# One audio-tower block on one core: new step orders for three engines and the DMA queue, new PSUM banks for eight steps

**Profiler page.** One profiled execution on the slowest core, in us unless ns is written; L12 is line 12 of the kernel. 1 busy time (PEld: TensorE's weight loads), 2 busy tenths in 40 slices (PEclk: granted clock), 3 DMA queues, 4 the chain that ended last, 5 costly groups with the idle time before them and its releaser, 6 DMA issues.

```text
span 1405.9 us, 28980 instructions
## 1 busy us (share of the span) xinstructions
PE 1340.6 (95%) x11692; PEld 623.7 (44%) x11692; DVE 1066.0 (76%) x2428; ACT 876.3 (62%) x1192; POOL 423.0 (30%) x795
## 2 busy tenths in 40 slices
PE   5679999999999999999999999999999999999995
PEld 4334444444444444444444444444444444444432
DVE  5368777788787788878778887777888777787753
ACT  2346666666766666666666666666667666665653
POOL 3222323233322323332332333233233323221113
PEclk9789999999999999999999999999999999999998
DMA  4000000000000000000000000000000000000000
GB/s 93 6 9 10 6 9 13 14 13 14 12 7 9 13 14 13 14 7 12 9 14 13 13 13 6 13 9 13 13 13 14 6 9 13 13 5 6 5 5 8
DMA packets 40750, 17.67 MB, mean 13 GB/s; under 512 B 34726, under 2 KB 40102, under 8 KB 40552
## 3 DMA queue, kind: packets, MB, share of 16 engines
q1 hardware_dynamic: 39928, 14.74, 4.2%
q10 hardware_dynamic: 688, 1.07, 0.4%
HBM read 10.72 MB, written 4.06 MB: 11 GB/s over the span
## 4 chain that ended last, share of the span: by engine, by line
PE 70%; DVE 25%; ACT 2%; issue 1%; DMA 1%; POOL 0%; ACTq 0%; SPq 0%; POOLq 0%; DVEq 0%
DVE mx L617 15%; PE psum L864 14%; PE psum L914 13%; PE psum L854 12%; PE psum L925 8%; PE psum L947 4%; PE psum L875 4%; DVE sn L640 3%; PE psum L830 3%; PE psum L959 3%; PE psum L1031 2%; PE psum L887 2%; PE psum L1013 1%; PE psum L937 1%; PE psum L824 1%
## 5 line engine op out<-in xcount | busy, mean ns | idle before, releaser
L617 DVE TENSOR_REDUCE mx<-psum 128x4 f32<-128x992 f32 x256 | 295.1, 1181 | 70.1 <-PE psum L887 70.0
L328 POOL TENSOR_TENSOR tanh<-kq 128x28 f32<-128x28 f32 (+8 forms) x283 | 133.6, 472 | 599.7 <-PE psum L959 588.5
L360 ACT ACTIVATE prob<-psum 124x992 f32<-124x992 f32 x256 | 254.2, 1007 | 53.1 <-PE psum L864 52.1
L347 ACT ACTIVATE hid<-psum 128x992 f32<-128x992 f32 x256 | 248.3, 996 | 36.8 <-PE psum L854 35.0
L864 PE MATMUL psum<-g,nst 64*124 64x496 f32 x1024 | 261.1, 599 | 6.2 <-DMA g<-mneg 3.3
L854 PE MATMUL psum<-n2st,w 64*128 64x496 f32 x1024 | 259.5, 606 | 5.4 <-DVE mx L617 2.5
L914 PE MATMUL psum<-hid,w 128*64 128x496 f32 x1024 | 238.7, 588 | 2.3 <-ACT hid L347 2.1
L925 PE MATMUL psum<-prob,nn 124*64 124x496 f32 x1024 | 232.5, 585 | 0.4 <-DVE cen L559 0.4
L311 POOL TENSOR_TENSOR yw<-yw 124x512 f32<-124x512 f32 x64 | 86.5, 1351 | 364.3 <-DVE yw L606 364.3
L366 ACT ACTIVATE ut<-psum 128x496 f32<-128x496 f32 x128 | 74.7, 584 | 160.5 <-PE psum L925 160.0
L354 ACT ACTIVATE yt<-psum,b 128x496 f32<-128x496 f32 x128 | 85.5, 668 | 72.3 <-PE psum L914 72.3
(11 more groups left out here) (116 smaller groups left out, 1608.5 us busy)
## 6 DMA issues: line engine op xcount, KB each, us to landing
xt<-in_xT SPq DMA_DIRECT2D x32, 128.0 KB, 2.1
xin<-in_x SPq DMA_DIRECT2D x32, 128.0 KB, 3.3
out<-res SPq DMA_DIRECT2D x32, 124.0 KB
const<-in_const SPq DMA_DIRECT2D x1, 524.0 KB, 6.0
hid<-in_W1T ACTq DMA_DIRECT2D x1, 512.0 KB, 8.0
w<-in_W2T SPq DMA_DIRECT2D x1, 512.0 KB
g<-mneg SPq DMA_DIRECT2D x32, 15.5 KB
den<-ut SPq DMA_DIRECT2D x32, 15.5 KB
```

Source lines behind the costliest of these rows:

```text
L328: last = nc.gpsimd.tensor_tensor(t[:, :, 0:r + 1], q[:, :, 0:r + 1], k[:, 0:rows, r:r + 1].broadcast_to([128, rows, r + 1]), ALU.add)
L347: nc.scalar.activation(hid[:, e % 4, :, :], banks_of(f"l1_{e}")[:, :, 0:PAIR], ACT.Relu).then_inc(drained[f"l1_{e}"], 1)
L360: nc.scalar.activation(prob[0:HALF, i % 4, :].rearrange("p (k n) -> p k n", k=2), banks_of(f"s{i}")[0:HALF, :, 0:PAIR], ACT.Exp).then_inc( ...
L617: V.tensor_reduce(to[:, :, 2 * four:2 * four + 2, b], banks_of(f"mx{i}")[:, :, 0:PAIR].rearrange("p r (k s) -> p r k s", k=2), AX.X, ALU.m ...
```

**Timings so far.**

| what | before |
|---|---|
| time, median of 3 | 1407.36 us |
| profiled execution: its own time, span | 1407.83 us, 1405.9 us |
| TensorE matmul busy | 1340.6 us (95%) |
| VectorE busy | 1066.0 us (76%) |
| ScalarE busy | 876.3 us (62%) |
| GpSimd busy | 423.0 us (30%) |
| granted TensorE clock | 0.986 of full |

**Computes.**

```python
def reference(x, ...):
    h = tok(x)                      # windows of 9 tokens: 256 -> 248 tokens
    h = h + attn(layernorm(h))      # 8 heads of 64 channels, over 248 tokens
    return h + ffn(layernorm(h))    # 8 experts, the best 2 by a gate

def tok(x):
    score = einsum('nwsu,u->nws', tanh(qry[:, :, None, :] + key + b), v)
    return einsum('nwsc,nws->nwc', x_win, softmax(score, axis=2))

def attn(v):
    q, k, val = heads(v @ WQ), heads(v @ WK), heads(v @ WV)
    A = softmax(einsum('bshc,bthc->bsth', q, k) * SCALE, axis=2)
    return merge(einsum('bsth,bthc->bshc', A, val)) @ Wout + bout

def ffn(x):
    top, idx = top_k(x @ Wg.T + bg, 2)
    combine = sum(softmax(top)[..., None] * one_hot(idx, 8), axis=-2)
    return sum(combine[..., e:e+1] * (relu(x @ W1[e].T + b1[e]) @ W2[e].T + b2[e])
               for e in range(8))
```

**Patch.** The lists that give each engine its order are rewritten. Every step stays, with the same instructions. On TensorE the list begins three steps earlier (`l1_3`, `s0` and `gate` move from its end to its start with a lag one higher, which leaves their place in the cycle as it was); `av0` goes ahead of `l2_1`, and `nst` ahead of `l1_7` and `l1_6`. Eight steps get another first bank: `agg`, `op`, `av0`, `sc`, `l2_3`, `scn`, `et`, `mt`. On ScalarE `scores_exp` 3 goes ahead of `relu` 2, `expert_out` 1 ahead of `attn_sums` 0, `norm1_cols` ahead of two relus, and `window_exp` goes from ahead of `gate_exp` to the end of the turn, behind `expert_out` 3 and 2. On VectorE `residual` goes ahead of `norm1`, `gate_ranks` behind it, and `gate_weights` goes from behind `window_weights` to behind `softmax_shift`; `window_out` and `normalise` 1 only pass the turn's border. On the DMA queue of SyncE the issues of a turn get another order. Every wait is worked out anew from these lists.

```diff
--- before.py
+++ after.py
@@ -30,15 +30,15 @@
 
 
 PE_STEPS = [
-    ("agg", 2, 3, 1), ("rb1", 4, 0, 2), ("rb0", 4, 4, 2), ("kq", 0, 6, 2), ("s2", 3, 2, 2), ("s1", 3, 0, 2),
-    ("hn", 2, 4, 2), ("s3", 3, 6, 2), ("l1_2", 5, 2, 2), ("op", 4, 4, 1), ("l2_1", 5, 0, 1), ("av0", 3, 5, 1),
-    ("av1", 3, 7, 1), ("h2n", 4, 4, 2), ("l1_7", 5, 2, 2), ("l1_6", 5, 4, 2), ("nst", 2, 0, 2), ("l1_4", 5, 6, 2),
-    ("s4", 3, 2, 2), ("g1", 2, 4, 2), ("g0", 2, 6, 2), ("s7", 3, 0, 2), ("mx7", 2, 2, 2), ("sc", 1, 4, 1),
-    ("s5", 3, 6, 2), ("mx6", 2, 0, 2), ("mx1", 2, 4, 2), ("l2_3", 5, 3, 1), ("scn", 1, 7, 1), ("l2_2", 5, 0, 1),
-    ("av2", 3, 2, 1), ("mx0", 2, 0, 2), ("n2st", 4, 6, 2), ("s6", 3, 4, 2), ("mx5", 2, 2, 2), ("l1_1", 4, 6, 2),
-    ("mx4", 2, 0, 2), ("et", 1, 5, 1), ("l1_0", 4, 2, 2), ("mx3", 2, 6, 2), ("mx2", 2, 0, 2), ("av3", 3, 5, 1),
-    ("rp", 1, 4, 1), ("yn0", 5, 0, 2), ("yn1", 5, 5, 2), ("mt", 2, 7, 1), ("l2_0", 4, 4, 1), ("l1_5", 4, 2, 2),
-    ("l1_3", 4, 0, 2), ("s0", 2, 4, 2), ("gate", 4, 6, 2)]
+    ("l1_3", 5, 0, 2), ("s0", 3, 4, 2), ("gate", 5, 6, 2), ("agg", 2, 2, 1), ("rb1", 4, 0, 2), ("rb0", 4, 4, 2),
+    ("kq", 0, 6, 2), ("s2", 3, 2, 2), ("s1", 3, 0, 2), ("hn", 2, 4, 2), ("s3", 3, 6, 2), ("l1_2", 5, 2, 2),
+    ("op", 4, 5, 1), ("av0", 3, 4, 1), ("l2_1", 5, 0, 1), ("av1", 3, 7, 1), ("h2n", 4, 4, 2), ("nst", 2, 0, 2),
+    ("l1_7", 5, 2, 2), ("l1_6", 5, 4, 2), ("l1_4", 5, 6, 2), ("s4", 3, 2, 2), ("g1", 2, 4, 2), ("g0", 2, 6, 2),
+    ("s7", 3, 0, 2), ("mx7", 2, 2, 2), ("sc", 1, 5, 1), ("s5", 3, 6, 2), ("mx6", 2, 0, 2), ("mx1", 2, 4, 2),
+    ("l2_3", 5, 2, 1), ("scn", 1, 3, 1), ("l2_2", 5, 0, 1), ("av2", 3, 2, 1), ("mx0", 2, 0, 2), ("n2st", 4, 6, 2),
+    ("s6", 3, 4, 2), ("mx5", 2, 2, 2), ("l1_1", 4, 6, 2), ("mx4", 2, 0, 2), ("et", 1, 4, 1), ("l1_0", 4, 2, 2),
+    ("mx3", 2, 6, 2), ("mx2", 2, 0, 2), ("av3", 3, 5, 1), ("rp", 1, 4, 1), ("yn0", 5, 0, 2), ("yn1", 5, 5, 2),
+    ("mt", 2, 2, 1), ("l2_0", 4, 4, 1), ("l1_5", 4, 2, 2)]
 LAG = {step: lag for step, lag, _, _ in PE_STEPS}
 BANK = {step: bank for step, _, bank, _ in PE_STEPS}
 PLACE = {step: n for n, (step, _, _, _) in enumerate(PE_STEPS)}
@@ -288,11 +288,11 @@
 
             set_up()
             for turn in range(TURNS):
-                stage(turn, 1, load_rows)
-                stage(turn, 4, denominators)
+                stage(turn, 3, maxima)
                 stage(turn, 0, load_columns)
-                stage(turn, 3, maxima)
                 stage(turn, 6, store)
+                stage(turn, 3, denominators)
+                stage(turn, 0, load_rows)
             for n in range(2):
                 sp.wait_ge(out_stored[n], 16 * (PAIRS // 2))
 
@@ -461,25 +461,25 @@
                 stage(turn, 0, keys_queries)
                 stage(turn, 3, scores_exp, 2)
                 stage(turn, 3, scores_exp, 1)
+                stage(turn, 3, scores_exp, 3)
                 stage(turn, 5, relu, 2)
-                stage(turn, 3, scores_exp, 3)
+                stage(turn, 5, expert_out, 1)
                 stage(turn, 3, attn_sums, 0)
-                stage(turn, 5, expert_out, 1)
                 stage(turn, 3, attn_sums, 1)
                 stage(turn, 4, h2_rows)
+                stage(turn, 2, norm1_cols)
                 stage(turn, 5, relu, 7)
                 stage(turn, 5, relu, 6)
-                stage(turn, 2, norm1_cols)
                 stage(turn, 5, relu, 4)
                 stage(turn, 3, scores_exp, 4)
                 stage(turn, 2, gram_out, 1)
                 stage(turn, 2, gram_out, 0)
                 stage(turn, 3, scores_exp, 7)
+                stage(turn, 5, gate_exp)
                 stage(turn, 3, scores_exp, 5)
-                stage(turn, 1, window_exp)
-                stage(turn, 5, gate_exp)
                 stage(turn, 5, expert_out, 3)
                 stage(turn, 5, expert_out, 2)
+                stage(turn, 1, window_exp)
 
         @block.vector
         def _(dve):
@@ -740,14 +740,16 @@
 
             set_up()
             for turn in range(TURNS):
+                stage(turn, 1, window_out)
+                stage(turn, 3, normalise, 1)
                 stage(turn, 3, normalise, 0)
                 stage(turn, 1, centre1)
                 stage(turn, 1, variance1)
-                stage(turn, 4, gate_ranks)
+                stage(turn, 3, residual)
                 stage(turn, 1, norm1)
                 if turn == 1:
                     set_up_products()
-                stage(turn, 3, residual)
+                stage(turn, 4, gate_ranks)
                 stage(turn, 3, centre2)
                 stage(turn, 3, variance2)
                 stage(turn, 3, norm2)
@@ -755,13 +757,13 @@
                 stage(turn, 0, score_rows)
                 stage(turn, 1, row_max, 6)
                 stage(turn, 0, softmax_shift)
+                stage(turn, 4, gate_weights)
                 stage(turn, 1, row_max, 1)
                 stage(turn, 0, softmax_norm)
                 stage(turn, 1, row_max, 0)
                 stage(turn, 1, row_max, 5)
                 stage(turn, 1, row_max, 4)
                 stage(turn, 0, window_weights)
-                stage(turn, 4, gate_weights)
                 stage(turn, 1, row_max, 2)
                 stage(turn, 1, row_max, 3)
                 stage(turn, 0, band_weights)
@@ -769,8 +771,6 @@
                 stage(turn, 4, weigh, 1)
                 stage(turn, 2, invert)
                 stage(turn, 3, gate_scores)
-                stage(turn, 0, window_out)
-                stage(turn, 2, normalise, 1)
 
         @block.tensor
         def _(pe):
@@ -1061,6 +1061,9 @@
                 last.then_inc(filled[f"yn{half}"], 1)
 
             for turn in range(TURNS):
+                stage(turn, 5, layer1, 3)
+                stage(turn, 3, score, 0)
+                stage(turn, 5, gate)
                 stage(turn, 2, window_sum)
                 stage(turn, 4, inverses, 1)
                 stage(turn, 4, inverses, 0)
@@ -1075,13 +1078,13 @@
                 stage(turn, 3, score, 3)
                 stage(turn, 5, layer1, 2)
                 stage(turn, 4, project)
+                stage(turn, 3, attend_sum, 0)
                 stage(turn, 5, layer2, 1)
-                stage(turn, 3, attend_sum, 0)
                 stage(turn, 3, attend_sum, 1)
                 stage(turn, 4, h2_rows)
+                stage(turn, 2, norm1_cols)
                 stage(turn, 5, layer1, 7)
                 stage(turn, 5, layer1, 6)
-                stage(turn, 2, norm1_cols)
                 stage(turn, 5, layer1, 4)
                 stage(turn, 3, score, 4)
                 stage(turn, 2, gram, 1)
@@ -1115,9 +1118,6 @@
                     set_up_experts()
                 stage(turn, 4, layer2, 0)
                 stage(turn, 4, layer1, 5)
-                stage(turn, 4, layer1, 3)
-                stage(turn, 2, score, 0)
-                stage(turn, 4, gate)
 
 
 def constants():
```

**Predicted.** The prediction took TensorE to bound the kernel (busy 931.00 of 940 us); 7 to 8 us for the gate weights' move and 1 us for the other swaps made 1407.4 - 8.4, about 1399 us, with 1388 to 1412 holding 8 times in 10.

**After the run.** The kernel now needs 0.72% less time.

The changed kernel takes 1399.09 us (median of 20 runs, 1391.46 to 1408.80) against 1408.35 us for the kernel before (20 runs, 1405.59 to 1413.30): a ratio of 0.9928 with a 95% interval of 0.9908 to 0.9948. The profiled execution is one of the short ones, 1391.82 us; it shows the change near its best, not at its median.

What follows compares the result with a forecast made beforehand.

Steps and rivals of the forecast that it cites:

- That TensorE waits 0.25 us for the last maximum, and that the move takes this wait away: TensorE's expert transposes: the second half stands 0.25 us behind the last row maximum; moving 0.75 us of gate weights covers it.
- That the window norm would absorb the gate weights and the later window exponential: VectorE's window norm product, held until GpSimd is done: up to 1.6 us ahead absorbed; exponential's delay under 1 us too.
- That the moved residual would find its input ready: VectorE's residual, like the moved transposes and DMA order, should find its inputs ready; no size given.
- That the move is worth 7 to 8 us: Gate weights on VectorE: their 0.75 us covers TensorE's 0.25 us wait in about 30 turns, 7 to 8 us less.
- That the other swaps are worth 1 us: Other order swaps: touch waits of weight loads that matmuls mostly hide; 1 us allowed for them together.
- The rival, that the rank product is itself held by GpSimd until the sums end: VectorE's rank product held until 697.65: maxima 1.75 us later, some 54 us in 31 turns, 1461 us; chance of slower 0.21.

**Why the prediction came out right, and which of its steps did not.**

The main cause is the place of four small operations on VectorE, the gate weights: the product of the gate's ranks and exponentials (the rank product), its sum, a reciprocal, and the weights. Behind the window weights they stood for 0.75 us ahead of the last two row maxima, and the second half of TensorE's expert transposes waited for the last of these in every turn. Moved ahead of the norm of the window softmax (the window norm) they take time that VectorE would have spent held by GpSimd, which means here that a VectorE product lasts until GpSimd's window sums end. In the old kernel, with this move and the exponential it needs alone, the time fell from 1406.61 to 1394.47 us and a turn from 41.23 to 40.80 us; in the changed kernel with this move alone undone, it was 1400.45 us with turns of 41.04 us, and TensorE's 0.25 us wait was back.

- **That TensorE waits 0.25 us for the last maximum, and that the move takes this wait away**: right. The wait is in the trace before and in the kernel with the gate weights put back, and it is gone where they are early.
- **That the window norm would absorb the gate weights and the later window exponential**: right. The norm's product ended 7.25 us after the start of GpSimd's window sums both before and after, though it started 1.2 us later. The window exponential ended at 689.99 us and the sum that reads it started at 690.03, right behind VectorE's maximum, so it cost next to nothing. The hold is not the only slack at this place: with seven of GpSimd's nine window sums left out the norm's product is not held, VectorE waits 1.08 us for TensorE behind the norm in the old order, and all the swaps together still shorten a turn from 41.06 to 40.48 us.
- **That the moved residual would find its input ready**: wrong, at no cost. VectorE now waits about 1.28 us in every turn for the output projection ahead of it. Its later wait for ScalarE's copy of `h` is shorter by as much, and no wait of TensorE for the residual shows in the trace after.
- **That the move is worth 7 to 8 us**: undersized. The step multiplied the idle gap shown, 0.25 us, by 30 turns. The move is worth 0.43 us of a turn, 12 us in the run of its own. The missing part stands in time shown as busy: the wait split the 32 expert transposes into two pieces of 16 that show 0.70 us each, 1.40 us together, and without it they show 1.21 us in one piece. So the split cost 0.25 us of gap and 0.19 us of longer pieces. From the first expert transpose to the transposes of the maxima TensorE needed 1.57 us (median of 23 turns) in both kernels with the gate weights late, and 1.14 us in both with them early.
- **That the other swaps are worth 1 us**: undersized. With the gate weights in their old place they shortened a turn by 0.19 us and the time by about 6 us. From the expert layer ahead of the output projection to the Gram products (start to start) the changed turn needs 11.66 us where the old one needed 11.78, and from there to the window scores 2.81 instead of 2.88. The first of these stands between the transposes `h2n` and the scores `s4`, 2.97 us instead of 3.09; TensorE's only new order there is `nst` ahead of two expert layers. That this swap alone does it is not shown.
- **The rival, that the rank product is itself held by GpSimd until the sums end**: given as all or nothing, 1.75 us in each of 31 turns and 1461 us. Its price for a turn was right and its frequency was not: it happens in a few turns of some executions. In an execution of 1399.35 us three rank products took 3.36 us instead of 0.31, and their turns lasted 42.97 us, 1.74 us more than an old turn and 2.35 us more than a usual new one, 7.05 us together. Two executions of 1391.2 and 1391.8 us had no rank product over 0.33 us. (The second had one window norm held early in the run, 3.00 us at 84.19 us, in a turn of 40.70 us where the first had 38.90.) The forecast had no term for such scattered holds.

So the forecast of 1399 us met the median of 1399.09 us by luck, with errors that cancel. The orders give about 17 us in an execution without held rank products (1391.8 against 1408.35 us; 0.61 us in each of some 28 turns), twice the 8.4 us forecast, and the median gives back 7 to 8 us of this, as much as about three held turns at 2.35 us. That the median's share is all holds is not shown: it is worked out from one trace of a longer execution. The longest, 1408.80 us, would need seven such turns, and no trace shows it. Seven of nine window sums left out of the changed kernel left a spread of 1 us in four runs (1380.40 to 1381.43 us), which fits; but four runs of the whole changed kernel also lay within 3.3 us (1388.18 to 1391.45 us), and the kernel before, whose rank product took at most 0.19 us in its trace, spread over 7.7 us in 20 runs (1405.59 to 1413.30 us), so part of the spread may have another source.

**What to carry to other kernels.**

When an engine that is 76% busy shows up in the chain that ended last, look at what stands in its order just ahead of the operation that the bound engine waits for, and move small independent work to a place where that engine is held or waits anyway. Price such a move by the distance between two marks of the bound engine before and after the wait, not by the idle gap alone: here the gap was 0.25 us and the gain 0.43, because the wait also split a run of small matmuls. And work put beside a busy GpSimd can be held itself now and then, so look at least and most durations in more than one execution.

**What the runs showed of the hardware that was not expected.**

- A VectorE product of two SBUF operands that starts while GpSimd runs a row of sums back to back has two outcomes. At the same point, 3.87 to 3.88 us into the sums, it took 0.31 us, to 0.05 us after the end of the sum that ran when it started (688.06 where that sum ended at 688.02), or 3.36 us, through the seven sums that followed to 0.05 us after the last. Which of the two comes varies between turns with the same program and the same timing. The window norm's product showed the same in the old kernel: 1.81 us in its usual turn, but 0.41 us at 242.77 and at 531.21 us.
- The Trainium skill, page "SBUF — State Buffer", section "SBUF: two separate sides", says that a VectorE operation with two SBUF inputs and a GpSimd operation that reads SBUF contend for a pair of ports, that whichever starts first holds it for its whole instruction, and that the other blocks. The trace agrees on the blocking: in the usual turns the product ended 0.05 us after the end of one sum. In the held turns, at 3.36 us, it waited through all seven sums that followed as well.
- A reduction in the same stretch was not lengthened: the one that follows the gate's rank product took 0.185 to 0.186 us in every turn of the first trace of the changed kernel, and 0.185 to 0.189 us in the old one, where it ran behind the sums.
